# Group 1's four-block loads kept whole, but cast, split and multiplied as pieces of two blocks

**Profiler page.** One profiled execution on the slowest core, in us unless ns is written; L12 is line 12 of the kernel. 1 busy time (PEld: TensorE's weight loads), 2 busy tenths in 40 slices (PEclk: granted clock), 3 DMA queues, 4 the chain that ended last, 5 costly groups with the idle time before them and its releaser, 6 DMA issues.

```text
span 129.6 us, 1381 instructions; the slowest of 8 cores (127.3 to 129.6 us)
## 1 busy us (share of the span) xinstructions
PE 102.8 (79%) x488; PEld 83.5 (64%) x488; DVE 88.3 (68%) x84; ACT 75.8 (59%) x70; POOL 10.0 (8%) x26
## 2 busy tenths in 40 slices
PE   0066769759393999997939996999999999999960
PEld 0044537447262786775627784888888889999960
DVE  0242737559072997976767776959897769879962
ACT  4163455290509667646755649468676676688541
POOL 3000000000000000000000000000000001852800
PEclk9999779985999599999996799999999999999996
DMA  3999999999999999999999999999999999996211
GB/s 86 257 313 232 308 360 347 335 281 371 373 340 316 350 336 345 304 359 348 339 327 349 356 318 349 332 311 330 332 338 335 357 330 321 320 284 215 100 55 40
DMA packets 9366, 38.88 MB, mean 300 GB/s; under 512 B 1040, under 2 KB 1936, under 8 KB 7184
## 3 DMA queue, kind: packets, MB, share of 16 engines
q1 hardware_dynamic: 9360, 38.80, 90.9%
HBM read 38.27 MB, written 0.52 MB: 299 GB/s over the span
## 4 chain that ended last, share of the span: by engine, by line
PE 44%; DMA 37%; ACT 9%; DVE 5%; SPq 2%; issue 2%; ACTq 0%; DVEq 0%
DMA raw<-adj 37%; PE acc L532 28%; PE tail L532 14%; ACT head L378 8%; DVE rest L476 4%; SPq L267 2%; PE rows L583 1%; PE rows_first L574 0%; ACT normed L389 0%; DVE centered L495 0%; DVE stats L424 0%; PE rows_low L574 0%; PE rows L574 0%; DVE mean_var L429 0%; DVE rstd L458 0%
## 5 line engine op out<-in xcount | busy, mean ns | idle before, releaser
L476 DVE TENSOR_TENSOR rest<-raw,head 128x1024 fp32r<-128x1024 f32 (+4 forms) x51 | 77.2, 1546 | 31.8 <-ACT head L378 24.7
L378 ACT CAST head<-raw 128x1024 fp32r<-128x1024 f32 (+4 forms) x51 | 65.7, 1309 | 42.7 <-DMA raw<-adj 27.5
L532 PE MATMUL acc<-head 128*128 128x512 f32 x56 | 17.2, 431 | 11.4 <-ACT head L378 11.4
L532 PEld LDWEIGHTS acc<-head 128*128 128x128 f32 x56 | 10.6, 202 | 16.8 <-ACT head L378 14.8
L532 PE MATMUL acc<-head,rest 128*128 128x512 f32 x56 | 19.2, 427 | 0.0
L532 PE MATMUL acc<-rest,head 128*128 128x512 f32 x56 | 18.8, 420 | 0.0
L532 PE MATMUL acc<-head,own_head 128*128 128x512 f32 x16 | 6.8, 511 | 10.8 <-ACT head L378 10.8
L532 PE MATMUL tail<-head,late_head 128*128 128x256 f32 x52 | 13.5, 288 | 0.2 <-ACT head L378 0.2
L532 PEld LDWEIGHTS acc<-head,rest 128*128 128x128 f32 x56 | 11.7, 209 | 2.7
L532 PEld LDWEIGHTS acc<-rest,head 128*128 128x128 f32 x56 | 11.7, 209 | 2.7
L532 PE MATMUL tail<-head,late_rest 128*128 128x256 f32 x52 | 13.2, 282 | 0.0
(11 more groups left out here) (65 smaller groups left out, 66.1 us busy)
## 6 DMA issues: line engine op xcount, KB each, us to landing
raw<-adj SPq DMA_DIRECT2D x14, 1152.0 KB, 18.8
raw<-adj SPq DMA_DIRECT2D x25, 512.0 KB, 18.4
raw<-adj SPq DMA_DIRECT2D x3, 1024.0 KB, 13.6
raw<-adj SPq DMA_DIRECT2D x7, 256.0 KB, 15.3
raw<-x_late SPq DMA_DIRECT2D x3, 512.0 KB, 18.3
own<-x_own SPq DMA_DIRECT2D x2, 256.0 KB, 7.0
residual<-h SPq DMA_DIRECT2D x1, 384.0 KB, 24.4
last_x<-x_late SPq DMA_DIRECT2D x1, 256.0 KB, 19.0
```

The lines of the kernel that those rows point to most:

```text
L378: nc.scalar.copy(head_of(load), raw_of(load)).then_inc(head_ready, 1)
L476: nc.vector.tensor_tensor(rest_of(load), raw_of(load), head_of(load).bitcast(fp32), ALU.subtract).then_inc(rest_ready, 1)
L532: last = nc.tensor.matmul(bank, x_part(i, first + j), ring[:, at + cols.start:at + cols.stop], start=opens, stop=closes and ends)
```

**Timings so far.**

| what | value |
|---|---|
| time, median of 2 runs | 131.07 us (131.0 to 131.13) |
| the profiled execution: its own time, and the span of its slowest core | 131.73 us, 129.6 us |
| spans of the eight cores | 127.3 to 129.6 us |
| TensorE matmul busy | 102.8 us (79%) |
| VectorE busy | 88.3 us (68%) |
| ScalarE busy | 75.8 us (59%) |
| DMA from HBM | 38.27 MB, 299 GB/s over the span |
| granted TensorE clock, slowest core | 0.939 over the span, 1.00 from 100 to 125 us |

**Computes.**

```python
def reference(x, adj, L0_gnn_h):        # x, h: 8192 x 128; adj: 8192 x 8192, all fp32
    ALPHA = 0.1
    y = (1.0 - ALPHA) * (adj @ x) + ALPHA * L0_gnn_h
    return _layernorm(x + y, axis=-1)   # mean and variance over the 128 features, eps 1e-5
```

**Patch.** The loads stay as they are: seven of four blocks for the lower half, and two of four blocks, seven of two and two of one for the upper half. But the list of pieces now has pieces of two blocks in place of those of four, and a list `JOINED` names the pieces that arrive with the load of the piece before them. `STEPS` (what ScalarE, VectorE and TensorE go by) and `LOADS` (what SyncE goes by) are no longer the same list. A place in the raw ring is freed when the last of its pieces has been subtracted. The fixed places of the copy, the transpositions and the statistics are renumbered: in blocks of its half, the copy of group 0's accumulator goes from 8 to 6, its transposition from 12 to 10, its statistics from 16 to 14; the sum of the lower half stays at 4, its transposition at 8 and its statistics at 12.

```diff
-LOW_HALF = [4] * 7
-HIGH_HALF = [4] * 2 + [2] * 7 + [1] * 2
+LOW_HALF = [2] * 14
+HIGH_HALF = [2] * 11 + [1] * 2
...
+JOINED = [LOW + 2 * n + 1 for n in range(7)] + [HIGH + 2 * n + 1 for n in range(2)]
...
+def load_of(step):
+    what, i = step
+    return (what, i - 1) if what == "adj" and i in JOINED else step
+
+def load_columns(load):
+    what, i = load
+    if what == "late":
+        return LATE_SIZES[i] * F
+    return columns(i) + (columns(i + 1) if i + 1 in JOINED else 0)
+
+def last_step_of(load):
+    what, i = load
+    return (what, i + 1) if what == "adj" and i + 1 in JOINED else load
...
+LOADS = [step for step in STEPS if load_of(step) == step]
...
-RAW_NEEDS = {load: AT[RINGED[over]] + 1 if over >= 0 else 0 for load, over in zip(RINGED, RAW_OVER)}
+RAW_NEEDS = {load: AT[last_step_of(RINGED[over])] + 1 if over >= 0 else 0 for load, over in zip(RINGED, RAW_OVER)}
...
-COPY_AT = [LOW + 2, X_TO + 3]
-VAR_AT = [LOW + 4, HIGH + 4]
-LAST_T_AT = HIGH + 1
-TURN_AT = [LOW + 3, HIGH + 2]
+COPY_AT = [LOW + 3, X_TO + 3]
+VAR_AT = [LOW + 7, HIGH + 6]
+LAST_T_AT = HIGH + 2
+TURN_AT = [LOW + 5, HIGH + 4]
...
+        def raw_part(step):
+            what, n = step
+            if what != "adj":
+                return raw_of(step)
+            at = RAW_PLACE[load_of(step)].start + (columns(n - 1) if n in JOINED else 0)
+            return raw[:, at:at + columns(n)]
...
-            for load in LOADS:                      # ScalarE
+            for step in STEPS:
...
-                act.wait_ge(landed[load], 16)
+                act.wait_ge(landed[load_of(step)], 16)
...
-                nc.scalar.copy(head_of(load), raw_of(load)).then_inc(head_ready, 1)
+                nc.scalar.copy(head_of(step), raw_part(step)).then_inc(head_ready, 1)
...
-                nc.vector.tensor_tensor(rest_of(load), raw_of(load), head_of(load).bitcast(fp32),
+                nc.vector.tensor_tensor(rest_of(step), raw_part(step), head_of(step).bitcast(fp32),
                                         ALU.subtract).then_inc(rest_ready, 1)
```

More of the change, by code:

```diff
@@ L84 @@
 H_BEFORE = 7
-LOADS = []
+STEPS = []
 for n in range(len(PIECES)):
     if n in OWN_BEFORE:
-        LOADS.append(("own", OWN_BEFORE[n]))
+        STEPS.append(("own", OWN_BEFORE[n]))
     if n in LATE_BEFORE:
-        LOADS.append(("late", LATE_BEFORE[n]))
-    LOADS.append(("adj", n))
-AT = {load: i for i, load in enumerate(LOADS)}
+        STEPS.append(("late", LATE_BEFORE[n]))
+    STEPS.append(("adj", n))
+AT = {step: i for i, step in enumerate(STEPS)}
+LOADS = [step for step in STEPS if load_of(step) == step]
 RINGED = [load for load in LOADS if load[0] == "adj" or load[0] == "late" and load[1] < len(LATE_SIZES) - 1]
@@ L106, in around @@
     return places, over
-RAW_PLACE, RAW_OVER = around([columns(i) if what == "adj" else LATE_SIZES[i] * F for what, i in RINGED], RAW_COLUMNS)
+RAW_PLACE, RAW_OVER = around([load_columns(load) for load in RINGED], RAW_COLUMNS)
 RAW_PLACE = dict(zip(RINGED, RAW_PLACE))
-RAW_NEEDS = {load: AT[RINGED[over]] + 1 if over >= 0 else 0 for load, over in zip(RINGED, RAW_OVER)}
+RAW_NEEDS = {load: AT[last_step_of(RINGED[over])] + 1 if over >= 0 else 0 for load, over in zip(RINGED, RAW_OVER)}
 HEAD_PLACE, HEAD_OVER = around([columns(i) for i in range(len(PIECES))], HEAD_COLUMNS)
@@ L265, in _ @@
                 else:
-                    source = adj[ENDS[n] - P * columns(n):ENDS[n]].rearrange("(p w) -> p w", p=P)
+                    source = adj[ENDS[last_step_of(load)[1]] - P * load_columns(load):ENDS[last_step_of(load)[1]]].rearrange("(p w) -> p w", p=P)
                 sp.dma_start(raw_of(load), source).then_inc(landed[load], 16)
@@ L366, in _ @@
             nc.scalar.activation(unused_root[:, :], eps_quarter[:, :], ACT.Sqrt)
-            for load in LOADS:
-                what, i = load
+            for step in STEPS:
+                what, i = step
                 if what == "adj":
@@ L469, in _ @@
                             make_unit_var(u)
-                dve.wait_ge(landed[load], 16)
-                dve.wait_ge(head_ready, AT[load] + 1)
+                dve.wait_ge(landed[load_of(step)], 16)
+                dve.wait_ge(head_ready, AT[step] + 1)
                 if what == "adj" and REST_OVER[i] >= 0:
                     dve.wait_ge(piece_used, REST_OVER[i] + 1)
-                nc.vector.tensor_tensor(rest_of(load), raw_of(load), head_of(load).bitcast(fp32),
+                nc.vector.tensor_tensor(rest_of(step), raw_part(step), head_of(step).bitcast(fp32),
                                         ALU.subtract).then_inc(rest_ready, 1)
@@ L641 @@
                 parts.insert(0, x_blocks[:, k:k + blocks].reshape(P, -1))
-            pieces.append(np.concatenate(parts, axis=1).ravel())
+            if i in JOINED:
+                pieces[-1] = np.concatenate([pieces[-1], *parts], axis=1)
+            else:
+                pieces.append(np.concatenate(parts, axis=1))
+        pieces = [piece.ravel() for piece in pieces]
         pieces += [turned[k:k + blocks, :, 1, c].transpose(1, 0, 2).ravel() for c, k, blocks in DIRECTS]
```

**Estimate beforehand.** TensorE was taken as the limit from about 103 us on, so only gaps count: 131.07 - 0.4 (gap closed) + 0.1 = about 130.8 us, between 130.2 and 131.5, with chance 0.97 of staying within 2%.

**Outcome.** Run time stayed within half a per cent, down by 0.43%.

| | before | after |
|---|---|---|
| time, median | 131.01 us (42 runs) | 130.63 us (43 runs) |
| ratio to before | | 0.9957 (95% interval 0.994 to 0.9973) |
| the profiled execution: own time, span of its slowest core | 131.73 us, 129.6 us | 130.79 us, 128.8 us |
| VectorE, ScalarE busy | 88.3, 75.8 us | 89.5, 77.4 us |
| last tail matmul ends, slowest core | 123.30 us (core 5) | 122.39 us (core 2) |

The kernel is faster by 131 x (1 - 0.9957) = 0.56 us (0.35 to 0.79). The ratios here leave disturbed runs out, so they are not the quotient of the two medians.

What follows compares the result with a forecast made beforehand.

Steps and rivals of the forecast that it cites:

- TensorE is the limit from about 103 us on: In group 1's two halves, TensorE runs almost without a gap until 123.3 us; matmuls and loads stay the same.
- The gap closes, 0.2 to 0.4 us: TensorE's wait for the cast behind ScalarE's copy of group 0's accumulator, until 106.08 us, disappears, winning 0.2 to 0.4 us.
- the two reasons: At that copy: TensorE ends group 0 about 0.48 us sooner; the first cast behind takes 0.62 us instead of 1.05.
- The row of the wait: Profile row where TensorE waits for the cast until 106.08 us: gap 0.21 us, by matmul spacing nearer 0.4.
- The cost: Issue overhead of cutting nine pieces: at most 1.7 us more on ScalarE, which absorbs it, and 1.35 on VectorE.
- a line of seven in 3.77 us: Profile row of seven back-to-back smaller subtractions on VectorE, taken to show that they overlap; the last ends at 122.6 us.
- the 0.1 us charged in the sum: Amount added to the forecast time, against the 0.4 us subtracted from 131.07 us.
- The way to the other side: VectorE falls behind by 1.35 us less half a microsecond's slack, TensorE waits for rests: about 131.9 us; no separate chance.
- The sum: Whole-kernel forecast: 131.07 - 0.4 + 0.1 = about 130.8 us.

**Why the prediction was right, and where its size was off.**

The main cause: the kernel got faster because a gap in TensorE's work disappeared. ScalarE copies group 0's finished accumulator between two casts, and the copy must wait for TensorE's last matmul of that group. Before, TensorE had four blocks' heads and four blocks' rests in hand when the copy could start, 12 matmuls or 1.44 us. The copy and the whole cast behind it took 1.59 us, from 104.49 to the next heads' matmul at 106.08, and TensorE stood. With two-block pieces TensorE still has 12 matmuls in hand, but the cast is shorter (0.62 against 1.05 us), and of the gap only 0.04 us is left. From its first to its last matmul of group 1's own stretch it took 20.27 us before and 19.83 to 19.85 us after, on cores with no other stall. The kernel's time fell by 0.56 us (0.35 to 0.79), to a ratio of 0.9957 to before. With only the first load of the lower half cut, which closes the gap and leaves eight of the nine loads whole, the ratio was 0.9956 (0.9928 to 0.9984). With only the upper half's loads cut, the gap stayed, the stretch was 20.26 us and the ratio 1.0005 (0.9969 to 1.0041). With whole pieces and the copy placed so early that TensorE idled 1.62 us, the ratio was 1.0112 (1.0045 to 1.0178). One run is less clear: with whole pieces and the copy four blocks later the gap went too (19.80 us), but the ratio was 0.9988 (0.9957 to 1.0018).

Point by point:

- *TensorE is the limit from about 103 us on, and only gaps can be won or lost.* Right for the slowest core, too simple for the rest. At 111 to 115 us TensorE waited for the upper half's two large loads on four of eight cores before (about 0.1 to 0.9 us) and on two after (0.4 and 0.6 us). Closing the gap was worth less on the average core, perhaps for this reason: its span fell by only 0.12 ± 0.14 us with the first load cut alone, and by 0.12 ± 0.16 with whole pieces and a later copy, where the stretch of unstalled cores fell by 0.41 and 0.47. In the traces before and after, the slowest core is the one whose stretch begins last (103.03 and 102.38 us) and it loses nothing to those two loads. That the gap counts in full on such a core fits the times, but no run isolates it.
- *The gap closes, 0.2 to 0.4 us, since the copy starts 0.48 us sooner and the cast behind it is shorter.* The closing is right, and the size is 0.43 us, just over the upper figure. Of the two reasons only the second counts. TensorE does finish group 0 sooner, with four of group 1's matmuls ahead of it in place of eight (0.47 us in place of 0.95), but what it has in hand behind that point begins sooner by as much and is 12 matmuls in both kernels. The row of the wait gave 0.21 us, because the modelled end of a matmul (0.28 us after its start) reaches past the point where the next one can begin (0.12 us). The spacing of starts gave it better: 0.37 us late, and 0.10 us more because the first matmul after the wait took 0.22 us before the next one, where 0.12 is usual; 0.04 us of this is still there after the change.
- *The cost: up to 1.35 us on VectorE and 1.7 on ScalarE, of which about 0.1 reaches the end.* About half of it came: averaged over the eight cores, the busy time rose from 88.35 to 88.94 us on VectorE and from 76.13 to 76.96 on ScalarE, by 0.6 and 0.8 us (the slowest cores, 5 before and 2 after, differ by 1.2 and 1.6, but they are not the same core). The forecast read the overlap of small subtractions from a line of seven in 3.77 us, of which two are of 256 columns and not 512, and took single durations for its upper figures. None of the added work is seen at the end: VectorE's last subtraction on the slowest core is done 0.63 us before TensorE's last matmul of this stretch ends, where it was 0.71 us, and TensorE waits for casts but for no subtraction. So the 0.1 us charged in the sum is not seen. The Trainium skill, page "Perfetto Trace Analysis", section "Optimizing Scalar/DVE Operations", says that breaking up instructions can let work finish sooner where ScalarE or VectorE are not saturated but cause bubbles elsewhere. This case's traces agree: a stretch 0.43 us shorter for 0.6 and 0.8 us more busy time.
- *What the sum left out.* A smaller cast also shortens the way from a late load to its first matmul: from the cast of the upper half's second load to the last matmul of the stretch took 9.25 us before and 8.58 us after, on the cores that wait there. What it is worth is not shown: in the run with only the upper half cut no core waited there. It is not needed for a gain of this size, since the run with only the lower half's first load cut kept the 9.25 us. With whole pieces and a later copy three cores waited for the upper half's loads, and the ratio was 0.9988, with both no gain and the full gain of the gap inside its interval.
- *The way to the other side, VectorE falling behind with its added work,* did not happen: the trace after the change shows no wait of TensorE for a subtraction in this stretch on any of the eight cores.

The sum said 0.27 us and the measurement 0.56 (0.35 to 0.79). The gap at its true size, 0.43 us and no cost, lies inside that interval. Whether the shorter way from late loads gives some of the rest stays open: the timings cannot split 0.43 from 0.56 us, and the run with whole pieces and no gap is compatible with either answer.

**What to carry to other kernels.**

When an engine in a shared in-order stream must wait for the bottleneck engine (a copy out of an accumulator, here), count what the bottleneck has in hand at that moment against the time until the waiting engine delivers again: the copy, one cast, the hand-over. Make that balance positive by a shorter cast behind the copy or by more work in hand, with smaller pieces around this one point or a later copy; the pieces elsewhere can stay as they are. Here the core that sets the time gained about the length of the gap, and the average core 0.12 us. And read the size of a gap from the spacing of the starts, comparing stretches of the same work on many cores rather than the spans of two slowest cores.

**What the runs showed of the hardware that was not expected.**

Cutting an operation in two cost less than single durations say. A cast of 1024 columns took 1.05 us and one of 512 took 0.62, but two of 512 back to back took 1.14 us, 0.09 more and not 0.19. Two subtractions of 512 took 1.29 us where one of 1024 took 1.22, 0.07 more and not 0.15. Core 2 of the changed kernel, timeline:

```profile
101.19 1.14 ACT L406 CAST head<-raw 128x512 fp32r<-128x512 f32 x2 [0.67 <-DMA raw<-adj]
112.87 1.29 DVE L504 TENSOR_TENSOR rest<-raw,head 128x512 fp32r<-128x512 f32 x2 [0.27 <-issue]
```

The Trainium skill, page "Perfetto Trace Analysis", section "Optimizing Scalar/DVE Operations", gives about 93 ns for ScalarE and 60 ns for VectorE on SBUF as the overhead of an instruction, and says that the profiled latency is about twice that because its second half overlaps with the next instruction. These rows agree: 0.09 and 0.07 us. So does the busy time averaged over the eight cores, which rose by 0.84 and 0.59 us for nine cuts, 0.09 and 0.07 us each.
